# A transformer tower with a class token: score products of the class token in pieces, value projections inside the attention, another order of loads

**Trace summary.** The page is one execution under the profiler, slowest core; times in us unless marked ns, Lnnn a source line. Parts: engine busy times, 40 slices in busy tenths (PEclk is TensorE's granted clock), DMA queues, the critical chain, the costliest instruction groups (busy, mean ns, idle before and its releaser), DMA issues.

```text
span 285.2 us, 4939 instructions; the slowest of 8 cores (275.5 to 285.2 us)
## 1 busy us (share of the span) xinstructions
PE 258.6 (91%) x1822; PEld 202.3 (71%) x1822; DVE 178.1 (62%) x451; ACT 115.7 (41%) x217; POOL 81.7 (29%) x128
## 2 busy tenths in 40 slices
PE   8498799996999996999999999999997959999784
PEld 8497567984776574586666576876653859989774
DVE  0677756477589573353536695975811498687972
ACT  1256323511354462323345464545652724225530
POOL 0631100110018521015315231332223261344441
PEclk9979999996699997765589999999996897799995
DMA  6994239995321769603305322220000000000031
GB/s 114 222 271 157 74 143 207 206 189 218 148 55 42 234 174 161 223 5 88 93 2 109 77 55 59 56 54 3 0 2 0 2 0 1 2 0 2 0 111 37
DMA packets 14252, 25.64 MB, mean 90 GB/s; under 512 B 2067, under 2 KB 5526, under 8 KB 14230
## 3 DMA queue, kind: packets, MB, share of 16 engines
q1 hardware_dynamic: 13942, 24.57, 33.9%
q10 hardware_dynamic: 288, 0.78, 1.7%
HBM read 14.85 MB, written 7.34 MB: 78 GB/s over the span
## 4 chain that ended last, share of the span: by engine, by line
PE 72%; DVE 9%; issue 5%; ACT 4%; DMA 4%; POOL 4%; SPq 0%; DVEq 0%; POOLq 0%; ACTq 0%
PE bank L1485 15%; PE bank L1553 10%; PE bank L1520 9%; PE bank L1571 8%; PE bank L1557 8%; PE bank L1791 6%; PE bank L1534 6%; DMA x_in<-in_x 4%; PE bank L1524 3%; PE bank L1746 3%; POOL prod L879 2%; PE bank L1859 2%; PE bank L1505 2%; ACT probs_room L907 1%; DVE qk L1358 1%
## 5 line engine op out<-in xcount | busy, mean ns | idle before, releaser
L1282 DVE TENSOR_REDUCE row_max<-bank 128x1 f32<-128x384 f32 (+3 forms) x128 | 57.7, 485 | 31.0 <-PE bank L1524 30.1
L907 ACT ACTIVATE probs_room<-bank 128x512 f32<-128x512 f32 (+1 forms) x96 | 48.5, 526 | 50.4 <-PE bank L1557 49.9
L1553 PE MATMUL bank<-q_stack,k_stack 80*128 80x512 f32 (+3 forms) x128 | 51.9, 416 | 1.2 <-ACT probs_room L907 1.2
L765 POOL TENSOR_SCALAR_AFFINE_SELECT probs_room<-probs_room 128x256 f32<-128x256 f32 x64 | 25.0, 414 | 92.5 <-ACT probs_room L907 92.5
L1520 PE MATMUL bank<-k_stack,q_stack 80*128 80x384 f32 (+3 forms) x128 | 40.9, 368 | 3.6 <-issue 3.0
L1520 PEld LDWEIGHTS bank<-k_stack,q_stack 80*128 80x128 f32 x128 | 24.7, 212 | 9.7 <-issue 8.2
L1553 PEld LDWEIGHTS bank<-q_stack,k_stack 80*128 80x128 f32 x128 | 28.0, 219 | 3.7 <-issue 1.6
L1746 PE MATMUL bank<-down_T,qk 128*128 128x256 f32 x128 | 20.9, 312 | 6.0 <-DVE qk L1086 6.0
L1524 PE MATMUL bank<-causal_b,ident_b 128*128 128x128 bf16 (+1 forms) x96 | 25.8, 268 | 0.0
L1571 PE MATMUL bank<-probs_room,v 128*32 128x512 f32 (+3 forms) x256 | 23.9, 525 | 1.5 <-POOL probs_room L765 1.5
L1557 PE MATMUL bank<-q_cross,k_cross 66*128 66x512 f32 (+1 forms) x64 | 23.9, 373 | 0.0
(11 more groups left out here) (199 smaller groups left out, 490.1 us busy)
## 6 DMA issues: line engine op xcount, KB each, us to landing
qk_scratch<-qk SPq DMA_DIRECT2D x8, 512.0 KB, 5.8
x_in<-in_x SPq DMA_DIRECT2D x12, 256.0 KB, 8.6
q_stack<-qk_scratch SPq DMA_DIRECT2D x16, 192.0 KB, 3.7
k_stack<-qk_scratch SPq DMA_DIRECT2D x16, 192.0 KB, 4.4
qk_scratch<-qk SPq DMA_DIRECT2D x8, 256.0 KB, 6.3
probs_room<-in_x SPq DMA_DIRECT2D x4, 256.0 KB, 7.3
q_stack<-rope SPq DMA_DIRECT2D x8, 128.0 KB, 2.4
k_stack<-rope SPq DMA_DIRECT2D x8, 128.0 KB, 2.4
```

Source lines behind the costliest of these rows:

```text
L765: ins = nc.gpsimd.affine_select(pair, pair, [[0, 2], [1, P]], ALU.is_ge, 0.0, base=0, channel_multiplier=-1)
L907: nc.scalar.activation(probs_T[:, at % P_RING, 512 * u:512 * u + n], of("sT", *head, u)[:, 0:n], ACT.Exp, scale=SCALE).then_inc(drained[ba ...
L1282: last = nc.vector.reduce_max(row_max[:, hd % 2, i:i + 1], of("s", k, hd, u)[:, c:c + P * (i + 1)], AX_X)
L1553: nc.tensor.matmul(dst[:, c:c + n], k_stack[0:ROWS, slot, keys], q_stack[0:ROWS, slot, j * P:T], start=j == tiles[0], stop=False, skip_gro ...
```

**Old kernel.**

| what | us |
|---|---|
| median of 3 runs (lowest, highest) | 287.32 (287.03, 301.51) |
| the profiled execution's own time | 287.72 |
| its span, slowest core (all cores) | 285.2 (275.5 to 285.2) |
| TensorE (PE) busy | 258.6 (91%) |
| VectorE (DVE) busy | 178.1 (62%) |
| ScalarE (ACT) busy | 115.7 (41%) |
| GpSimd (POOL) busy | 81.7 (29%) |
| mean granted TensorE clock, slowest core (all cores) | 0.891 (0.891 to 0.935) |

**Task.**

```python
h = einsum('bhid,oi,od->bho', x, weighted_sum, weight)      # x: (16, 512, 256, 4)
h = concatenate([cls_tok, h], axis=1)                       # 513 tokens, 256 features
# attention on n = layernorm(h): 16 heads of 16, latent 128, shared rotary part of 32, causal
c = n @ W_kv_down; k = c @ W_k_up; v = c @ W_v_up; q = n @ W_q
k_rope = rotary(c @ W_k_rope); q_rope = rotary(n @ W_q_rope)
scores = (q k^T per head + q_rope k_rope^T) / sqrt(48); masked above the diagonal
h = h + (softmax(scores) @ v) @ W_o
# FFN on layernorm(h): ternary weights (sign(w) where |w| > half the mean of |w|), rms-normed inputs
h = h + ternary_linear(gelu(ternary_linear(layernorm(h), w_up)), w_down)
```

**Patch.**

- s0 is one chunk before and eight after: each of its four token tiles is cut in two. It now stands ahead of the value projections in the front.
- The two value projections of image 0 leave the first part and go to slots 0 and 2 of the first attention (F_SLOTS). Two token units of image 1 leave the first part too (7 chunks n before, 5 after); the 24 other chunks of that front get new slots in the first attention, where there were 15.
- Of the ternary chunks, 10 and 10 stand in the two attentions, where there were 18 and 2.
- The loads of the rotary rows for pairs 1 to 3 of image 0 are issued by ScalarE, between pieces of s0, and no longer by SyncE between its stack loads.
- On SyncE the wait for the scratch of q and k, second half, comes behind the load of the FFN's upper weights; pairs 6 and 7, the stores of image 1 and its cross rows come ahead of the wait for the ternary step and the load of the FFN's lower weights.

```diff
--- before.py
+++ after.py
@@ -56,6 +56,7 @@
     RING = 2
     G_RING = 4
     WARM = 128
+    S0_PIECES = 2 * TT
     at, n_const = constant_layout(H, T)
 
     XU = KT // 2
@@ -278,7 +279,7 @@
 
         assert B == 2
         SLOTS = 3 * H
-        F_CHUNKS, B_CHUNKS, G_CHUNKS = PAIRS * XU + 14, 2 + 4, PAIRS * GU + 3
+        F_CHUNKS, B_CHUNKS, G_CHUNKS = PAIRS * XU + 13 + S0_PIECES, 2 + 4, PAIRS * GU + 3
         W_CHUNKS, C_CHUNKS, U_CHUNKS, T_CHUNKS = 4, 7, WEIGHTS * (ABS_STEPS + TERNARY_STEPS + 2), 5
 
         def slots_of(**fillers):
@@ -289,14 +290,15 @@
                     slots[slot] += which
             return slots
 
-        SCHEDULE_0 = "ffffcwffffwwfwfwnfnfcffcfcfcfcfncfnnnnfff"
-        N_SLOTS = [2, 2, 6, 7, 9, 12, 18, 21, 25, 27, 29, 29, 32, 37, 39]
-        U_SLOTS = [[13, 14, 16, 17, 19, 20, 21, 24, 25, 28, 37, 38, 40, 41, 43, 44, 46, 47], [6, 13]]
+        SCHEDULE_0 = "ffffcwffffwwfwfwnfnfcffcfcfcfcfncfffnfffnfff"
+        N_SLOTS = [1, 3, 5, 6, 8, 9, 12, 15, 18, 21, 23, 25, 27, 29, 31, 32, 34, 35, 37, 38, 40, 41, 43, 45]
+        F_SLOTS = [0, 2]
+        U_SLOTS = [[18, 19, 21, 22, 24, 26, 28, 30, 32, 34], [0, 1, 3, 4, 6, 7, 9, 10, 12, 13]]
         B_SLOTS = [[15, 18, 21, 27, 38, 41], [15, 23, 25, 33, 45, 50]]
         SCHEDULE_3 = "tgDgtdgDgdggdDtgdgDdgDgdteDeegeeeteeeee"
         parts = [
             {"front": 0, "schedule": SCHEDULE_0},
-            {"attend": 0, "front": 1, "schedule": slots_of(n=N_SLOTS, u=U_SLOTS[0])},
+            {"attend": 0, "front": 1, "schedule": slots_of(f=F_SLOTS, n=N_SLOTS, u=U_SLOTS[0])},
             {"attend": 1, "back": 0, "schedule": slots_of(u=U_SLOTS[1], b=B_SLOTS[0], B=B_SLOTS[1])},
             {"back": 1, "schedule": SCHEDULE_3},
         ]
@@ -307,7 +309,7 @@
                               ("u", U_CHUNKS), ("t", T_CHUNKS)):
             assert text.count(which) == chunks, which
 
-        EARLY = SCHEDULE_0.count("n")
+        EARLY = PAIRS * XU - 1
 
         na = [sum("attend" in q for q in parts[:k]) for k in range(len(parts) + 1)]
         nf = [sum("front" in q for q in parts[:k]) for k in range(len(parts) + 1)]
@@ -408,8 +410,14 @@
             count_up("features", "fT0", k, 1)
             yield
             for unit in (("c", k), ("q", k, 0), ("rot", k), ("k", k, 0), ("rope", k), ("q", k, 1),
-                         ("k", k, 1), ("v", k, 0), ("v", k, 1), ("s0", k)):
+                         ("k", k, 1)):
                 place_filler(unit)
+                yield
+            place_filler(("s0", k))
+            for _ in range(S0_PIECES):
+                yield
+            for p in range(PAIRS):
+                place_filler(("v", k, p))
                 yield
 
         def place_weights():
@@ -686,29 +694,28 @@
                     x_used(1, u)
                     load_x(1, XU + u)
                 for j in range(1, GH):
-                    load_rope(j)
                     load_stack(0, j)
                 project(0, 0, 1)
-                scratch_written(0, 1)
 
 
                 x_used(1, PAIRS * XU - 1)
                 sp.dma_start(x_flat.rearrange("p (t n) -> p t n", n=FF),
                              w_ffn_up.rearrange("(t p) n -> p t n", p=P)).then_inc(s_ffn_in, 16)
+                scratch_written(0, 1)
                 for j in (4, 5):
                     next_pair(1, j)
                     load_stack(0, j)
                 project(1, 1, 0)
+                next_pair(1, 6)
+                load_stack(0, 6)
+                project(1, 1, 1)
+                next_pair(1, 7)
+                load_stack(0, 7)
+                sp.wait_ge(*read("rope", 1))
+                load_cross(1)
                 sp.wait_ge(s_ternary, TERNARY_STEPS)
                 sp.dma_start(x_flat.rearrange("p (t n) -> p t n", n=D),
                              w_ffn_down.rearrange("(t p) n -> p t n", p=P)).then_inc(s_ffn_in, 16)
-                next_pair(1, 6)
-                load_stack(0, 6)
-                sp.wait_ge(*read("rope", 1))
-                load_cross(1)
-                next_pair(1, 7)
-                load_stack(0, 7)
-                project(1, 1, 1)
                 for t in range(FT):
                     scratch_written(1, t)
                 for j in (0, 1):
@@ -890,6 +897,11 @@
                 def load(dst, src, semaphore):
                     act.dma_start(dst, src).then_inc(semaphore, 16)
 
+                def load_rope(j):
+                    for w, stack in ((0, q_stack), (1, k_stack)):
+                        load(stack[CONTENT:ROWS, 2 * j:2 * j + 2, :].bitcast(F32),
+                             rope[w * DR:(w + 1) * DR, 0:1, :].bitcast(F32).broadcast_to([DR, 2, T]), s_stack[j])
+
 
                 load(weight_all, tok_weight.unsqueeze(0).broadcast_to([P, DIN, D]), s_tok_in)
                 load(const[:, 0:rope_first], constants[:, 0:rope_first], s_const)
@@ -1058,6 +1070,12 @@
                     half("k", 1, 1)
                     yield
                     if k == 0:
+                        act.wait_ge(*read("rope", 0))
+                    for n in range(S0_PIECES):
+                        if k == 0 and 1 <= n < GH:
+                            load_rope(n)
+                        yield
+                    if k == 0:
                         act.wait_ge(s_ones, 1)
                     for u in range(PAIRS):
                         act.wait_ge(*full("v", k, u))
@@ -1068,7 +1086,6 @@
                                         .rearrange("p (n d) -> p n d", d=HD))
                         last.then_inc(drained[bank_of[("v", k, u)]], 1)
                         yield
-                    yield
 
                 run_parts(attend, front, back, ffn, weights, cls, ternary, cls_row)
 
@@ -1453,8 +1470,8 @@
                     yield
                     half_of("k", 1, 1)
                     yield
-                    yield
-                    yield
+                    for _ in range(S0_PIECES - 1):
+                        yield
                     dve.wait_ge(*full("s0", k))
                     s0 = of("s0", k)[:, 0:TT * 2 * H].rearrange("p (i c n) -> p i c n", c=2, n=H)
                     link(nc.vector.tensor_scalar(neg_s0[:, image, :, :], s0[:, :, 0, :], -1.0, None,
@@ -1462,6 +1479,8 @@
                     nc.vector.tensor_tensor(neg_s0[:, image, :, :], neg_s0[:, image, :, :], s0[:, :, 1, :],
                                             ALU.subtract).then_inc(drained[bank_of[("s0", k)]], 1)
                     yield
+                    for _ in range(PAIRS):
+                        yield
 
                 run_parts(attend, front, back, ffn, weights, cls, ternary, cls_row)
 
@@ -1832,6 +1851,27 @@
                     yield
                     fill(("k", k, 1), claim("k", k, 1)[:, :], from_latent("k_up", P))
                     yield
+                    for t in range(FT):
+                        pe.wait_ge(*read("q", k, t))
+                    if k == 0:
+                        pe.wait_ge(*read("cls", 2))
+                    dst = claim("s0", k)
+                    for i in range(TT):
+                        cols = slice(i * P, i * P + P)
+
+                        pairs = [(dst[:, 2 * i * H:2 * (i + 1) * H], qk[:, 0, 0, t, cols],
+                                  k0_both[:, t, :, :].rearrange("p c n -> p (c n)")) for t in range(FT)]
+                        first_half = dst[:, 2 * i * H:(2 * i + 1) * H]
+                        pairs += [(first_half, qk[:, 0, 1, t, cols], k0_both[:, t, 0, :]) for t in range(FT)]
+                        pairs.append((first_half, prod[:, cols], k0_rope[:, :]))
+                        for n, (sums, lhsT, rhs) in enumerate(pairs):
+                            last = nc.tensor.matmul(sums, lhsT, rhs, start=n + i == 0,
+                                                    stop=n == len(pairs) - 1, skip_group_check=True)
+                            if n == FT:
+                                yield
+                        if i == TT - 1:
+                            last.then_inc(filled[bank_of[("s0", k)]], 1)
+                        yield
                     for u in range(PAIRS):
                         dst = claim("v", k, u)
                         for i in range(2):
@@ -1841,25 +1881,6 @@
                                             for a, c in HALVES])
                         last.then_inc(filled[bank_of[("v", k, u)]], 1)
                         yield
-
-                    for t in range(FT):
-                        pe.wait_ge(*read("q", k, t))
-                    if k == 0:
-                        pe.wait_ge(*read("cls", 2))
-                    dst = claim("s0", k)
-                    for i in range(TT):
-                        cols = slice(i * P, i * P + P)
-
-                        pairs = [(dst[:, 2 * i * H:2 * (i + 1) * H], qk[:, 0, 0, t, cols],
-                                  k0_both[:, t, :, :].rearrange("p c n -> p (c n)")) for t in range(FT)]
-                        first_half = dst[:, 2 * i * H:(2 * i + 1) * H]
```

(20 more changed lines are left out.)

**Effect.** New time over old: 0.9477, so faster.

The changed kernel takes 271.1 us (median of 270.62, 271.07 and 273.49); the ratio to the kernel before is 0.9477, 95% interval 0.9407 to 0.9547, so some 15 us less. The prediction was 275.5 us, 267 to 284.

What follows compares the result with a forecast made beforehand. TensorE was taken as the bound, with only its gaps and low-clock stretches to win: 2.7 + 4.4 + 2.3 + 3.0 + 10 = 22 us ideally, 12 counted, giving 275.5 us, range 267 to 284.

Steps and rivals of the forecast that it cites:

- the three places: Attention opening, the stand at 108.9 us and the clock fall at 124 us: TensorE gaps and slow clock, ideally 22 us.
- the third term: Clock fall at 124 us, no gap before it, right after 24 narrow products and eight shift rows: about 10 us.
- The load order: At 108.9 us TensorE stands 2.33 us for pair 6, then slow clock costs about 3.0 more; pair 6 now goes first.
- The opening: Start of the attention: 2.7 us of TensorE idle and about 4.4 lost at 0.50, to be filled by moved work.
- The idle term: Attention opening: TensorE loses 2.7 us of 11.7 waiting for the second image's normalisation and behind row maxima.
- the discount from 22 to 12 us: Whole sum: 12 of 22 us counted, for VectorE in the opening, eight ternary steps, falls elsewhere and the slowest core.
- The way to a slower kernel: Earlier attention outruns stack loads on full DMA engines, clock falls after each new gap: some 290 us; slower by over 2%: 0.08.

**Why the prediction was right, and where its sum was too small.**

The forecast was 275.5 us with 267 to 284, and faster; measured were 271.1, with the ratio 0.9477. The direction and the three places held; the gain was some 4 us larger than forecast.

**The main cause.** The time came from TensorE's clock in the two attentions, not from less work. On the median core the time at the granted clock of 0.50 (1.2 GHz of 2.4) fell from 37.7 to 6.8 us there, worth 15.5 us, and idle time from 8.5 to 5.0, worth 3.5; corrected for 4.2 us of work that was moved in, the attentions are 17.6 us shorter. The rest of the kernel is as long as it was (62.0 and 61.9 us).

**The block of narrow products was the dearest.** The prediction put the fall at 124 us, which had no gap before it, down to the 24 products of the class token (s0), of 16 or 32 columns, in a row, and priced it at 10 us. With the blocks of both images made whole again in the changed kernel, the attentions took 9.3 us more: full clock up to the second image's block, 0.51 for 14 us behind it, TensorE busy 14.00 of 14.00. Cutting the blocks up alone, on the kernel before, made the attentions 7.5 us shorter. Eight shift rows (matmuls with two columns of weights) follow the block, and the prediction named them with it. They don't begin the fall: in two kernels with the whole block, on 15 of 16 cores, the clock fell before the block's last product had ended, on one of them to 0.50 from 120.7 us on, with the shift rows starting at 121.78. How much they add to its length no run shows.

What the prediction didn't see is that the block is not followed by a fall each time. It read core 1, where the fall lasts 20.5 us. Three of the eight cores of the kernel before (0, 2 and 7) kept the clock at 1.00 through the same block and for 10.5 us behind it, so that there the third term was nothing. Core 0 of the kernel before, ahead of the block, over it and behind it:

```profile
117.20:119.10 1.90, 1.90 (x15) 1.77 (x16) 0.78 (x3) 1.08 (x4) 0.00 (x0) 1.00 0.00 0
119.10:121.90 2.80, 2.80 (x26) 2.72 (x25) 1.07 (x3) 0.90 (x2) 0.77 (x2) 1.00 0.01 3
121.90:132.40 10.50, 10.50 (x69) 7.69 (x69) 8.24 (x23) 5.84 (x12) 5.30 (x7) 1.00 0.33 75
```

On these three the stand ahead of it was longer (3.8 to 4.1 us against 1.8 to 2.7), and with it the fall behind that stand (10.2 us against 6.8); why the block then cost nothing is open. The slowest core, which sets the time, was not one of them.

The Trainium skill, "TensorE: Matmul & The Clock Gate", section "Why this matters for your kernels", says to leave no long idle gaps of TensorE between bursts of matmuls, as such a gap takes the clock back to its lower level. By that rule, a stand of 13.14 us in a variant with the old load order agrees, with 0.50 over its last ten us; the fall behind the narrow products had no gap before it, and there the measurement decides.

**The load order.** The prediction charged 2.3 us of standing and 3.0 of slow clock to a load of two heads' rows (pair 6) that stood behind a wait for the ternary step and behind 1 MB of weights. Moving that one load ahead of both, alone on the kernel before, made the attentions 5.5 us shorter: the term was sized right. The Trainium skill, "DMA: Bandwidth & Descriptors", section "Queues, rings and completion order", says that each DMA engine takes the descriptors of a ring in order. The trace agrees: in the kernel before the megabyte was issued at 100.72 and landed at 108.40; the load's two parts, issued at 101.14 and 101.76, landed at 109.17 and 111.10, and the scores that needed them began at 111.19. Issued ahead of the megabyte, the two parts landed 3.4 and 4.5 us after their issue. What the prediction didn't see is a tie within the change: with the ternary steps in their new, later slots the old order would have cost a stand of 13.14 us and the whole gain (ratio to the kernel before 1.0017).

**The opening** of the attention was priced at 2.7 us of idle time and 4.4 of slow clock, and was expected to stay bound by VectorE in part. The clock came out as priced: in the attention's first 20 us the kernel before has 3.4 to 10.2 us at 0.50, the kernel after none on any core. With the value projections and two token units put back ahead of the attention, a fall there returned on seven of eight cores (6.8 to 10.2 us) and the kernel took 273.4 us where a variant with them inside took 269.9 on the same chip, so 3.5 us. The idle term was too large: in those 20 us it went from 2.7 to 1.5 us, so 1.2 were won, and these chunks don't explain them, as with the chunks put back it is 1.6. VectorE is the busier there (17.9 of 20 us, 13.9 before), and TensorE still waits 1.0 us for its row maxima.

**The step that failed** is the discount from 22 to 12 us. Of the terms on core 1, most came: its attentions went from 164.4 to 149.3 us with 4.2 us more work in them, 19.3 in all. Two of the reasons for the discount were worth little: VectorE's share in the opening left 1.5 us of idle time, and no new fall came up, for with eight more ternary chunks beside it the second attention kept full clock but for one stretch of 6.8 us at its end. The third, that the slowest of eight cores decides, did show and was small: the median core's span went from 282.8 to 265.1 us, 17.7 less, the slowest core's from 285.2 to 268.7, 16.5 less, as its first scores began 3.7 us later than the median core's. By the timed runs the gain is about 15 us. So some 7 us should have been taken off where 10 were.

**The way to a slower kernel**, an attention that outruns its stack loads, did not come: first scores start 4.4 us earlier and no load is waited for. Moving the rotary loads back to SyncE changed nothing (attentions 149.3 and 149.4 us), so that part of the change brings nothing here.

What stays open: why three cores of the kernel before had no fall behind the block, how much the shift rows add to its length, and why on two cores a fall of 10.2 us stayed when only the block was cut up.

**What to carry to other kernels.**

Where TensorE is busy without a gap, look at the granted clock before counting the gain as nil: here four fifths of what the attentions gave (15.5 of 19.0 us) lay in stretches of low clock, much of it behind a block of narrow matmuls, and was won by spreading them among wide ones. Look at all cores, as the same block cost one core ten us and another nothing. In an issuing engine's program put the small load that is needed soonest ahead of big ones and of waits on other work, and check each move of that other work against the order again. Charge a fall of the clock at half its length and add the idle time; here that came out 1.4 us too high in 17.6.

**What the runs showed of the hardware that was not expected.**

- The granted clock fell to 0.50 with TensorE at 100% busy, within or behind 24 products of 16 or 32 columns: for 13.7 to 23.9 us on all eight cores of two kernels (blocks made whole again; one load moved ahead in the kernel before). In the kernel before it was 20.5 us on four cores, 10.2 on one, and on three there was none, with the clock at 1.00 through the block and 10.5 us behind it.
- Such a fall outlasts its cause: the block takes 2.7 us, and the scores of 128 to 512 columns behind it ran at half clock for up to 23.5 us with TensorE busy 23.50 of 23.50.
- The fall behind a stand for one load grew with the stand. In the kernel before with s0 in pieces the eight cores stood 1.3 to 3.9 us for it: 1.3 us had no fall behind it, 1.6 to 2.4 us one of 3.4 us, and 2.7 to 3.9 us one of 6.8 us. The stand's length alone doesn't set it: in the opening of the kernel before all eight cores stood 2.1 us, and the fall behind it was 3.4 us on five and 10.2 on three.
